# First attention: scores copied to SBUF rows piece by piece, exponentials in place, seven PSUM banks in one ring

## The edit

Each piece of scores goes to the next free bank of the ring; VectorE copies it to its place in the SBUF row and takes its maximum in the same instruction (this is what "early" did). After the row's maximum, ScalarE takes the exponentials in place in SBUF, in 3 pieces of 512, 1536 and 256 columns instead of 5 out of PSUM. So the ring has 7 banks in the first attention (0 to 4, 6, 7); the second attention takes banks 0 to 4 out of it when it starts and gives them back at its end, where its first two `s1` steps and its first `pv1` wait for the last users of those banks in the ring. The last 256 columns of row 2 alternate between two places. In the last two slots of a block the value products come after the scores, and two of them stand in the last slot.

```diff
+EC = [(0, CHUNK), (CHUNK, 3 * CHUNK), (4 * CHUNK, NTOK - 4 * CHUNK)]
...
+def values(b, n, j):
+    of = {0: (n - 2, [NT - 2]), 1: (n - 2, [NT - 1]), 2: (n - 2, []), NT - 1: (n - 1, [j - LAG0, j - LAG0 + 1])}
+    m, tiles = of.get(j, (n - 1, [j - LAG0]))
+    if m < 0:
+        return []
+    return [("pv", b, m, t) for t in tiles] + ([("oevac", b, m)] if NT - 1 in tiles else [])
...
-    last = len(QC) - 1
-    if n < NB and k == last:
-        s += [("scores", b, n, row % TPB, last), ("row_max", b, n, row % TPB)]
...
-    if n >= 1:
-        g = (n - 1) * NT + j - LAG0
-        if g >= 0:
-            s.append(("pv", b, g // NT, g % NT))
...
-    if n < NB and k < last:
-        s.append(("scores", b, n, row % TPB, k))
-    if n < NB and k >= last:
-        s.append(("exp", b, n, row % TPB, k - last))
-    if k < 3 and (TPB + 1 if b else 1) <= row <= NB * TPB:
-        s.append(("exp", b, (row - 1) // TPB, (row - 1) % TPB, k + 2))
+    products = values(b, n, j)
+    if j < NT - 2:
+        s += products
+    if n < NB and k < len(QC):
+        s.append(("score", b, n, row % TPB, k))
+    if n < NB and k == len(QC) - 1:
+        s.append(("row_max", b, n, row % TPB))
+    if j >= NT - 2:
+        s += products
+    if n < NB and k == len(QC):
+        s.append(("exp", b, n, row % TPB, 0))
+    if 1 <= k + 1 < len(EC) and (TPB + 1 if b else 1) <= row <= NB * TPB:
+        s.append(("exp", b, (row - 1) // TPB, (row - 1) % TPB, k + 1))
...
-        merge(beside, {end + 4: [("o1t", b, 4), ("o1add", b, 4)], end + 7: [("o1t", b, 5), ("o1add", b, 5)]})
+        merge(beside, {end + 3: [("o1t", b, 4), ("o1add", b, 4)], end + 5: [("o1t", b, 5), ("o1add", b, 5)]})
...
+def ring_banks():
+    free = [RING0, RING0 + 1, 0, 1, 2, 3, 4]
+    had, bank, before = {}, {}, {}
+    for step in PLAN:
+        kind, b = step[0], step[1]
+        taken = {("s1", 0): (0, 1), ("s1", 1): (2, 3), ("pv1", 0): (4,)}.get((kind, step[-1]), ())
+        if taken:
+            before[step] = [had[i] for i in taken]
+            free = [i for i in free if i not in taken]
+        given = {("s1", LB * NT - 1): ((0, 1), ("s1", b, LB * NT - 2)), ("pv1", LB * NT - 2): ((2, 3), ("s1", b, LB * NT - 1)),
+                 ("o1evac", LB - 1): ((4,), step)}.get((kind, step[-1]))
+        if given:
+            free += given[0]
+            had.update({i: given[1] for i in given[0]})
+        if step in ORDER["ring_full"]:
+            bank[step] = free.pop(0)
+            free.append(bank[step])
+            before[step] = [had[bank[step]]] if bank[step] in had else []
+            had[bank[step]] = step
+    return bank, before
...
-                    act.activation(p_rows[:, ROW_BUFFER[r, n % 2], a:a + w], ps[:, c, 0:w], ACT.Exp,
-                                   bias=negmax[:, r % 2:r % 2 + 1],
-                                   accum_out=dparts[:, n, r, c:c + 1]).then_inc(p_rows_ready, 1)
...
+                    n, r, u = step[2:]
+                    act.wait_ge(row_max_ready, at(row_max_ready, "row_max", b, n, r))
+                    part = row_part(n, r, *EC[u])
+                    act.activation(part, part, ACT.Exp, bias=negmax[:, r:r + 1],
+                                   accum_out=dparts[:, n, r, u:u + 1]).then_inc(p_rows_ready, 1)
...
-                elif kind == "scores":
                     n, r, c = step[2:]
-                    dve.wait_ge(scores_done, at(scores_done, *step))
-                    link(dve.tensor_reduce(mx[:, c:c + 1], ps[:, c, 0:QC[c][1]], AX.X, ALU.max))
...
+                    dve.tensor_scalar(row_part(n, r, a, w), ring_bank(step)[:, 0:w], 1.0, None, ALU.mult, ALU.max,
+                                      accum_out=mx[:, row % 2, c:c + 1]).then_inc(score_ready, 1)
...
-                    row = n * TPB + r
-                    if row > (TPB if b else 0):
-                        pe.wait_ge(p_rows_ready, at(p_rows_ready, "exp", b, (row - 1) // TPB, (row - 1) % TPB, c))
...
-                    pe.wait_ge(p_rows_ready, at(p_rows_ready, "exp", b, n, TPB - 1, chunk_of(j)))
-                    transpose3(step, lambda k: p_rows[:, ROW_BUFFER[k, n % 2], j * 128:(j + 1) * 128])
+                    pe.wait_ge(p_rows_ready, at(p_rows_ready, "exp", b, n, TPB - 1, piece_of(j)))
+                    transpose3(step, lambda k: row_part(n, k, j * 128, 128))
...
-                        pe.wait_ge(p_rows_ready, at(p_rows_ready, "exp", b, NB - 1, TPB - 1, 3))
+                        wait_ring(step)
```

More of the change, by code:

```diff
@@ L39, with piece_of @@
 ROW_BUFFER = {(0, 0): 1, (0, 1): 0, (1, 0): 3, (1, 1): 2, (2, 0): 4, (2, 1): 4}
[L42 to L50, removed]
+def piece_of(j):
+    return next(u for u, (a, w) in enumerate(EC) if a <= j * TILE < a + w)
+def values(b, n, j):
[4 more added lines that the diff above has]
+    return [("pv", b, m, t) for t in tiles] + ([("oevac", b, m)] if NT - 1 in tiles else [])
 def attention0(b, n, j):
@@ L69, in attention0 @@
         s += {4: [("ot", b, n - 2)], 15: [("tnt", b, n - 2)]}.get(j, [])
-    if n >= 1:
-        g = (n - 1) * NT + j - LAG0
-        if g >= 0:
-            s.append(("pv", b, g // NT, g % NT))
-        if g >= 0 and g % NT == NT - 1:
-            s.append(("oevac", b, g // NT))
-    if n < NB and k < last:
-        s.append(("scores", b, n, row % TPB, k))
-    if n < NB and k >= last:
-        s.append(("exp", b, n, row % TPB, k - last))
-    if k < 3 and (TPB + 1 if b else 1) <= row <= NB * TPB:
-        s.append(("exp", b, (row - 1) // TPB, (row - 1) % TPB, k + 2))
+    products = values(b, n, j)
[11 more added lines that the diff above has]
+        s.append(("exp", b, (row - 1) // TPB, (row - 1) % TPB, k + 1))
     if n == NB and b:
@@ L130, in early @@
         for c, slot in enumerate(banks):
-            merge(s, {slot: [("early", b, r, c)]})
-        merge(s, {top: [("early_max", b, r)]})
+            merge(s, {slot: [("score", b, 0, r, c)]})
+        merge(s, {top: [("row_max", b, 0, r)]})
         for u, slot in enumerate(exps):
-            merge(s, {slot: [("early_exp", b, r, u)]})
+            merge(s, {slot: [("exp", b, 0, r, u)]})
     return s
@@ L141, in merge @@
         slots.setdefault(slot, []).extend(steps)
-SOON = ("expert", "scaled", "kproj", "vproj", "qproj", "early", "early_max", "gates")
+SOON = ("expert", "scaled", "kproj", "vproj", "qproj", "score", "row_max", "gates")
 def first_stage():
@@ L164, in batch @@
     m, end = NB - 1, LB * NT
-    beside = {0: [("pv", b, m, NT - 3), ("pv", b, m, NT - 2)],
+    beside = {0: [("pv", b, m, NT - 2)],
               1: [("pv", b, m, NT - 1), ("oevac", b, m), ("rowsum", b, m)],
@@ L214 @@
     "qproj": ["ring_full", "q_hi_ready", "q_lo_ready"],
-    "early": ["ring_full", "early_ready"], "early_max": ["early_max_ready"], "early_exp": ["early_exp_ready"],
-    "scores": ["scores_done"], "row_max": ["row_max_ready"], "exp": ["p_rows_ready"],
+    "score": ["ring_full", "score_ready"], "row_max": ["row_max_ready"], "exp": ["p_rows_ready"],
     "pt": ["ring_full", "pt_hi_ready", "pt_lo_ready"], "pv": ["pv_done"], "oevac": ["o_chan_ready"],
@@ L226 @@
 }
-LAST = {"early": "early_ready", "fold": "bias_left", "gn_dev": "gn_dev_ready", "gn_var": "gn_var_ready", "se_in": "se_hidden_ready", "se_out": "se_exp_ready",
+LAST = {"score": "score_ready", "s1": "p1_exp_ready", "o1evac": "o1_chan_ready", "fold": "bias_left", "gn_dev": "gn_dev_ready", "gn_var": "gn_var_ready", "se_in": "se_hidden_ready", "se_out": "se_exp_ready",
         "kproj": "k_lo_ready", "vproj": "v_lo_ready", "baset": "base_tok_ready",
@@ L234 @@
 CHAINED = {"stat": 1, "gn_dev": 2, "se_out": 6, "rowsum": 3, "ot": 2, "ln": 6, "o1add": 5, "uln": 6, "router": 8, "gates": 3,
-           "expert": 3, "scores": 1, "lnapply": 2, "uapply": 2}
+           "expert": 3, "lnapply": 2, "uapply": 2}
 def linked(step):
@@ L255 @@
 RING = list(ORDER["ring_full"])
+def ring_banks():
[18 more added lines that the diff above has]
+    return bank, before
+RING_BANK, BANK_BEFORE = ring_banks()
 def build(nc, x, wqkv, channel, se, ew, eb, y):
@@ L296, in build @@
         q_lo = sb("q_lo", [128, 2, BW], F32R)
-        p_rows = sb("p_rows", [128, 5, NTOK])
+        row_space = sb("row_space", [128, 5 * NTOK + EC[-1][1]])
         pt_hi = sb("pt_hi", [128, PTS, BW], F32R)
@@ L309, in build @@
         o_chan = y_out[:, 0, :]
+        p_rows = row_space[:, 0:5 * NTOK].rearrange("p (s w) -> p s w", s=5)
         terms = p_rows[:, 2, LW:LW + 2 * 5 * 128].rearrange("p (s a w) -> p s a w", s=2, a=5)
@@ L330, in build @@
         se_h, se_e, ysig, yscale, yshift, se_tmp = [gs[:, i:i + 1] for i in range(6, 12)]
[L331 to L335, removed]
+        mx = sb("mx", [128, 2, len(QC)])
+        negmax = sb("negmax", [128, TPB])
+        dparts = sb("dparts", [128, NB, TPB, len(EC)])
         rg = sb("rg", [128, 3, TPB])
@@ L377, in build @@
         q_lo_ready = signal("q_lo_ready")
[L378 to L381, removed]
+        score_ready = signal("score_ready")
```

(72 more changed lines are left out.)

## What the kernel has to compute

```python
def _L0_conv_ref(x, Wq, bq, Wk, bk, Wv, bv, se_w1, se_w2, gamma):
    xf = x.reshape(b, c, n)                                  # c = 128, n = 2304
    q = jnp.einsum('oc,bcn->bon', Wq, xf) + bq[None, :, None]
    k = jnp.einsum('oc,bcn->bon', Wk, xf) + bk[None, :, None]
    v = jnp.einsum('oc,bcn->bon', Wv, xf) + bv[None, :, None]
    energy = jnp.einsum('bci,bcj->bij', q, k)
    attn = jax.nn.softmax(energy, axis=-1)
    out = jnp.einsum('bcj,bij->bci', v, attn).reshape(b, c, h, w)
...
# layer 0
x = x + _L0_conv_ref(_gn(x), ...)
# layer 1
t = _to_tokens(x)
t = t + _L1_attn_ref(_ln_t(t))          # softmax attention of tokens with themselves
t = t + _L1_ffn_ref(_ln_t(t), ...)      # top 2 of 8 experts
x = _from_tokens(t, x)
```

## Baseline

| what | value |
|---|---|
| time, median of 3 runs | 2785.39 us (2783.7 to 2786.59) |
| the profiled execution | 2784.48 us, its span 2782.6 us |
| granted TensorE clock, mean | 0.993 |
| PE busy | 2626.6 us (94%) |
| PE weight load busy | 2368.6 us (85%) |
| DVE busy | 2163.1 us (78%) |
| ACT busy | 2020.0 us (73%) |
| POOL busy | 476.6 us (17%) |
| chain that ended last | PE 64%, DVE 20%, ACT 8%, issue 6% |

### One profiled run, no edit

One profiled execution on the slowest core, in us unless ns is written; L12 is line 12 of the kernel. 1 busy time (PEld: TensorE's weight loads), 2 busy tenths in 40 slices (PEclk: granted clock), 3 DMA queues, 4 the chain that ended last, 5 costly groups with the idle time before them and its releaser, 6 DMA issues.

```text
span 2782.6 us, 45820 instructions
## 1 busy us (share of the span) xinstructions
PE 2626.6 (94%) x15334; PEld 2368.6 (85%) x15334; DVE 2163.1 (78%) x5601; ACT 2020.0 (73%) x4224; POOL 476.6 (17%) x840
## 2 busy tenths in 40 slices
PE   6999999999999999999999999999999999999996
PEld 5889988889888998889988899888988889888995
DVE  6886878878788787887778877888778887788775
ACT  4768777677776787767867678677777777776773
POOL 0000220023101231011300123002230022300233
PEclk9999999999999999999999999999999999999997
DMA  1000000000000000000000000000000000000000
GB/s 37 1 18 1 7 7 1 18 7 7 7 1 18 7 10 4 1 18 7 10 4 1 21 4 12 1 1 21 7 9 1 1 21 7 10 1 1 7 7 12
DMA packets 11319, 23.13 MB, mean 8 GB/s; under 512 B 1360, under 2 KB 7760, under 8 KB 11088
## 3 DMA queue, kind: packets, MB, share of 16 engines
q1 hardware_dynamic: 11088, 20.20, 2.1%
HBM read 10.76 MB, written 9.44 MB: 7 GB/s over the span
## 4 chain that ended last, share of the span: by engine, by line
PE 64%; DVE 20%; ACT 8%; issue 6%; POOL 1%; DMA 0%; ACTq 0%; SPq 0%; DVEq 0%; POOLq 0%
PE ps L1071 19%; PE ps L1073 18%; PE ps L1072 18%; PE ps L1085 9%; DVE mx L865 5%; DVE pt_lo L891 4%; ACT pt_hi L656 3%; ACT p_rows L638 2%; DVE pt_lo L970 2%; ACT p_rows L691 1%; DVE u_tok L947 1%; ACT pt_hi L700 1%; ACT p_rows L725 1%; DVE negmax L885 1%; DVE xt_lo L965 1%
## 5 line engine op out<-in xcount | busy, mean ns | idle before, releaser
L656 ACT ACTIVATE pt_hi<-ps 128x384 fp32r<-128x384 f32 x864 | 425.1, 492 | 344.0 <-PE ps L1085 338.5
L891 DVE TENSOR_TENSOR pt_lo<-ps,pt_hi 128x384 fp32r<-128x384 f32 x864 | 479.0, 555 | 169.8 <-ACT pt_hi L656 161.7
L691 ACT ACTIVATE p_rows<-ps,shift 128x768 f32<-128x768 f32 x432 | 390.4, 904 | 218.1 <-PE ps L1073 207.4
L970 DVE TENSOR_TENSOR pt_lo<-p_rows,pt_hi 128x768 fp32r<-128x768 f32 x432 | 420.9, 974 | 136.8 <-ACT pt_hi L700 135.1
L1085 PE MATMUL ps<-ident,p_rows 128*128 128x128 f32 x2736 | 453.1, 275 | 41.9 <-DVE pt_lo L891 25.8
L1085 PEld LDWEIGHTS ps<-ident,p_rows 128*128 128x128 f32 x2736 | 331.6, 140 | 153.3 <-issue 71.8
L865 DVE TENSOR_REDUCE mx<-ps 128x1 f32<-128x512 f32 x615 | 378.7, 632 | 45.5 <-PE ps L1073 22.2
L638 ACT ACTIVATE p_rows<-ps,negmax 128x512 f32<-128x512 f32 x615 | 397.9, 647 | 20.6 <-DVE negmax L885 14.1
L700 ACT ACTIVATE pt_hi<-p_rows 128x768 fp32r<-128x768 f32 x432 | 365.6, 846 | 41.2 <-PE ps L1073 1.8
L1071 PE MATMUL ps<-pt_hi,v_hi 128*128 128x384 f32 x864 | 358.4, 415 | 2.5 <-ACT y_out L665 2.5
L1071 PE MATMUL ps<-xt_hi 128*128 128x384 f32 x864 | 304.8, 353 | 0.0
(11 more groups left out here) (170 smaller groups left out, 5303.8 us busy)
## 6 DMA issues: line engine op xcount, KB each, us to landing
x_chan<-x SPq DMA_DIRECT2D x24, 384.0 KB, 3.8
y<-y_out SPq DMA_DIRECT2D x48, 192.0 KB, 1.9
t_tok<-eb SPq DMA_DIRECT2D x1, 516.0 KB, 5.6
t_tok<-ew SPq DMA_DIRECT2D x1, 516.0 KB, 6.4
p_rows<-wqkv SPq DMA_DIRECT2D x1, 192.0 KB, 3.4
se_sb<-se SPq DMA_DIRECT2D x1, 68.0 KB, 4.6
biases<-channel SPq DMA_DIRECT2D x1, 2.0 KB, 4.9
```

The lines of the kernel that those rows point to most:

```text
L656: act.activation(pt_hi[:, slot, :], ring_bank(step)[:, 0:BW], ACT.Copy)\
L691: act.activation(p1_f[:, w % 2, :].rearrange("p (s w) -> p s w", s=2), ps[:, 2 * (w % 2):2 * (w % 2) + 2, 0:BW], ACT.Exp, bias=shift[:, :])\
L891: dve.tensor_tensor(pt_lo[:, slot, :], ring_bank(step)[:, 0:BW], pt_hi[:, slot, :], ALU.subtract).then_inc(pt_lo_ready, 1)
L970: dve.tensor_tensor(p1_lo[:, w % 3, :], p1_f[:, w % 2, :], p1_hi[:, w % 3, :], ALU.subtract).then_inc(p1_lo_ready, 1)
```

## Measured

Faster: a run takes 2.3% less time than it did.

| | before | after |
|---|---|---|
| time, median of the runs | 2784.55 us (2783.28 to 2786.59) | 2719.87 us (2717.11 to 2722.56) |
| the profiled execution's span | 2782.6 us | 2715.1 us |
| PE busy | 2626.6 us (94%) | 2591.4 us (95%) |
| DVE busy | 2163.1 us (78%) | 2135.2 us (79%) |
| ACT busy | 2020.0 us (73%) | 1952.5 us (72%) |

The kernel became faster: the ratio is 0.9767, with a 95% interval of 0.975 to 0.9784, or 64.7 us less.

The account below looks back on a forecast made before the run. TensorE was taken to bound the first attention, with its waits on the path. Ring waits 40 us plus delayed products 8 us minus hand-over 8 us made 40 us less, 2745 us, range 2712 to 2782 us.

Parts of the forecast that it names:

- TensorE bounds the first attention, and its waits for the two-bank ring go: First attention: TensorE is busy 58.40 of 60 us in its body; seven banks should remove most of its ring waits.
- These waits are worth some 50 us, 40 of them recovered: TensorE's ring waits: 39.7 us in 79 places, plus about 0.17 us hidden per pause, some 50 us; 40 us counted as gain.
- The copy costs exactly the reduce that it replaces; VectorE loses nothing: VectorE in the first attention: the copy with its maximum costs 687 ns, the same as the reduce, so no gain or loss.
- ScalarE does roughly half a microsecond per row less, off the path: ScalarE's exponentials: three pieces per row instead of five save roughly half a microsecond per row, off the critical path.
- Two delayed products cover 8 us of the waits at block heads: Head of a block: exponential waits mostly stay because the row's maximum comes last; two delayed value products cover 8 us.
- The hand-over at the second attention costs 8 us: Start of the second attention: first steps wait for the last transposes' split in banks 0 to 3, about 1 us per image.
- The long exponential may delay `pt_hi` until the value products starve, about 2800 us: First attention: the 1536-column exponential delays pt_hi, pt_lo and copies; value products starve about 0.15 us per slot; slower, chance 0.13.

Follow-up runs that it names:

- the kernel with two rings: Against the changed kernel, scores rotate in banks 0 to 4 alone and every other user keeps banks 6 and 7; 2818.16 us, ratio to before 1.0134.

## Looking back

### Why the prediction was right, and where its terms were not

**The main cause of the 64.7 us.** TensorE bounds the first attention. Before it could transpose a tile of probabilities (or project, or transpose anything else) it had to wait until ScalarE and VectorE had taken the contents out of one of only two PSUM banks that are used in turn, the ring. Copying the scores to SBUF frees the five banks in which they used to wait for their row's maximum, and these join the ring. With the copy and the in-place exponentials kept, but everything other than scores back on two banks, the kernel took 2818.16 us, 98 us above the changed kernel. With three banks for scores and four for everything else it took 2722.65 us, the changed kernel's time within its error. With one ring of only four banks for scores and everything else it took 2744.64 us. So four banks behind the transposes are enough, if the scores have some of their own. The Trainium skill, page "Perfetto Trace Analysis", section "Matmuls", advises that independent matmul groups rotate through PSUM banks so that ScalarE's and VectorE's evacuation of one overlaps the next; these runs agree: at two banks the rotation was too short here (2818.16 us), at four long enough (2722.65 us).

**"TensorE bounds the first attention, and its waits for the two-bank ring go": right.** In the second image (index 1) the rounds with scores went from 135.6 to 129.2 us and the last round, which has only transposes and products, from 23.3 to 20.4 us. No matmul waits for `pt_lo` (the low half that VectorE splits off the transposed probabilities) of the first attention any more.

**"These waits are worth some 50 us, 40 of them recovered": the mechanism was right, the size was not.** The term was taken from one row of named waits, 39.7 us in 79 places, plus 0.17 us of hidden pause each. Two more rows of the same ring stood in the profile: transposes that waited for `t_late` (10.7 us, 14 places) and projections that waited for `pt_lo` (7.0 us, 32 places). All three are gone in the changed kernel. Together they are 57.4 us in 125 places, by the same reckoning some 79 us, an estimate. Not all of it reached the time, because other named waits of matmuls grew: for the exponentials from 2.1 to 16.6 us, for `y_out` (a bank's evacuation by ScalarE) from 10.1 to 17.3 us. The 98 us against the otherwise equal kernel with two banks are more still, since the longer ring also absorbs costs that the change itself brings (below), which the forecast entered only as a risk.

**"The copy costs exactly the reduce that it replaces; VectorE loses nothing": right.** The main instruction took 684 against 687 ns. The copy writes out its accumulator, and each has a read of 83 ns beside it, 59.8 us for 720, but that read lies inside the end of the copy: the next instruction can start 0.61 us after a copy, against 0.60 us after a reduce. The Trainium skill, page "VectorE: DVE Perf Modes", section "Two Vector instructions with no wait between them", states that an operation with an accumulator output is two instructions; the trace agrees, with 720 reads for 720 copies. VectorE's busy time did not grow (2163.1 us before, 2135.2 us after).

**"ScalarE does roughly half a microsecond per row less, off the path": right.** Its busy time fell from 2020.0 to 1952.5 us, 0.55 us for each of the 123 rows that changed from five pieces to three. (Adding up the lengths of the pieces and their accumulator reads would give more, as the reads overlap the work beside them.) Going back to five pieces, with seven banks, gave 2714.18 us: the work that was saved there was worth nothing.

**"Two delayed products cover 8 us of the waits at block heads": no gain against the kernel before, and too small as a repair.** The first transposes of a block need the first exponentials of its last row, and in the changed kernel that row's maximum and first exponential come about 2 us after its last piece of scores. With the two products in their old order the weight loads of the transposes waited 51.7 us for exponentials and the kernel took 2737.18 us, 17.3 us more than the changed kernel. The changed kernel waits 29.9 us, the kernel before 24.3 us. So the new order repairs most of a cost that the new scheme brings, and does not win 8 us on top.

**"The hand-over at the second attention costs 8 us": the cause was wrong, the size near by accident.** In the trace the first steps of the second attention follow the products without a pause, while the second attention of that image is 1.7 us longer, some 12 to 14 us over the images if they are alike. It is just as long (183.1 us) in the kernel whose scores kept their own five banks, where those steps wait for nothing late. The loss is spread over small waits at the start and beside the early rows of the next image (the first value product's wait is 0.3 us longer); which part of the change brings it was not settled.

**"The long exponential may delay `pt_hi` until the value products starve, about 2800 us": the delay exists, but it costs time only with a short ring.** `pt_hi` is the high half, which ScalarE takes out of the bank first. With two banks for the transposes, splitting the 1.57 us exponential brought the kernel from 2818.16 to 2802.56 us, 15.6 us. With seven banks the split moved the time by nothing that the intervals separate. The ring absorbs the delay.

**The sum** was 40 + 8 - 8 = 40 us, 2745 us; measured were 2719.87 us, 64.7 us less than before and inside the range of 2712 to 2782 us. The term of the ring was too small, by the two rows that it left out and by what the ring absorbs besides; the shares of the two were not separated. The 8 us of the delayed products and the 8 us of the hand-over cancel in the sum, though neither stood for what happened. Of the 36 us by which the kernel with two rings exceeds the kernel before, the long exponential is 15.6 us. The rest stays when that exponential is split, and with it stay the waits for `pt_lo` of the transposes of `y_out` (a block's output), 21.4 us against 3.3 us before; why these are longer than in the kernel before was not tested.

### What to carry to other kernels

Count the banks (or buffers) behind each producer on the bounding engine, and give scarce PSUM to the one whose way out is long: here copying finished scores to SBUF was worth it only because the freed banks went to the transposes (2719.87 against 2818.16 us), and four of them were enough. Before a ring of banks is priced, add up every row of waits that ends with a reader of these banks: here one row of three was counted, 39.7 of 57.4 us. Each named wait of a pipelined engine is also a lower bound, short by about the overlap of two matmuls (0.17 us here). When a dependent step is moved later (maximum, then exponential in place), move independent work ahead of what waits for it in the same change: two products in the right place were worth 17.3 us. Lengths of instructions on one engine may not simply be added: an accumulator read that overlaps its neighbours costs less than its row says.

### What the runs showed of the hardware

- A ScalarE exponential in place in SBUF took 0.721, 1.570 and 0.506 us for 512, 1536 and 256 columns, 0.829 ns for each further column between the first two; out of PSUM 512 columns took 0.690 us. The Trainium skill, page "ScalarE: Activation LUTs", section "Step-by-step: what each stage is for", gives 0.833 ns per element; the trace agrees with 0.829 ns.
- An instruction that also writes out its accumulator has a read of its own in the profile, 83 ns on VectorE and 191 ns on ScalarE in the kernel after, and both overlap other work. On VectorE the read lay inside the end of the copy: the next instruction started 0.61 us after a copy of 512 columns, against 0.60 us after a reduce without such a read. On ScalarE, in the kernel before, the read started 0.57 us after a 0.69 us exponential, and the next instruction 0.10 us after the read:

```profile
506.94 0.69 ACT L638 ACTIVATE p_rows<-ps,negmax 128x512 f32<-128x512 f32 x1
507.51 0.21 ACT L638 ACTIVATION_READ_ACCUMULATOR p_rows<-ps,negmax 128x1 f32 x1
507.61 0.50 ACT L656 ACTIVATE pt_hi<-ps 128x384 fp32r<-128x384 f32 x1
```
